# Transposes of the identity put into idle stretches of TensorE: in the local attentions, behind the second layer of block 1, and in the causal prologue

## The diff under test

It adds seven groups of `keep_warm`, in six places: 14 transposes behind step 0 and 6 inside step 1 of the local attention (the 14 in block 1 alone, the 6 in block 3 too; both in both layers), 38 behind the last `down` of block 1, 42 behind the projections of the causal block and 20 ahead of its first maxima, and 8 in the first key step ahead of the first scores. The 14 wait first for a semaphore (`unit`) for which the next transposes wait as well. Nothing else is changed.

```diff
@@ def step(i):
                     turn_p(i - 1, 0)
+                    if i == 1:
+                        keep_warm(nc, K, ps[:, 5, 0:P], 6)
                     turn_o(i - 2)
                     turn_p(i - 1, 1)
@@ for i in range(N): step(i)
                         pe.wait_ge(S["v_out"], TILE_BASE[L] + 2)
                         keep_warm(nc, K, ps[:, 7, 0:P], 14)
+                    if which == 0 and i == 0:
+                        pe.wait_ge(S["unit"], TILE_BASE[L + 1] - 1)
+                        keep_warm(nc, K, ps[:, 5, 0:P], 14)
@@ end of a layer
                 down(NGR - 1)
+                if which == 0 and l + 1 == DEPTH:
+                    keep_warm(nc, K, ps[:, 0, 0:P], 38)
@@ causal prologue
             quarter = MAX_BASE[1] // 4
+            keep_warm(nc, K, ps[:, 7, 0:P], 42)
             turn_next(FIRST_TURN[0])
             turn_next(FIRST_TURN[0] + 1)
             pe.wait_ge(S["c_bias"], 1)
             pe.wait_ge(S["c_biased"], NT // 4)
             pe.wait_ge(S["c_v"], NT // 4)
+            keep_warm(nc, K, ps[:, 5, 0:P], 20)
             for k, t in enumerate(FIRST_TURN):
@@ key steps
                 for unit in lots[0]:
                     max_unit(unit)
+                if s == 0:
+                    keep_warm(nc, K, ps[:, ACC, 0:P], 8)
                 if kt == 0:
                     pe.wait_ge(S["c_q"], HG * (n + 1))
                 score_pair(n, kt, 0)
```

## What the kernel has to compute

```
x = x + 0.5 * ffn(layernorm(x))      # block 1: 2 layers of: shift, q/k/v, l2norm, rotary,
                                     #   local attention (window 64), shift, layernorm, gated MLP
x = x + attn(layernorm(x))           # block 2: q/k/v, rotary, causal softmax over 2048 keys, projection
x = x + 0.5 * ffn(layernorm(x))      # block 3: the network of block 1 again
```

```
for l in range(2):                   # ffn
    q, k, v = split(shift_token(x) @ wqkv)
    q, k = rotary_xpos(l2norm(q) * qs, l2norm(k) * ksc)
    x = x + local_attention(q, k, v) @ wo
    a, g = split((layernorm(shift_token(x)) * lg + lb) @ w1 + b1)
    x = x + (a * gelu(g)) @ w2 + b2
```

## Where the time went without the edit

| what | value |
|---|---|
| measured time, median of 2 runs | 752.47 us (752.19 to 752.75) |
| the profiled execution: its own time | 736.62 us |
| its span, slowest core (core 7) | 734.8 us |
| spans of all cores | 730.5 to 734.8 us |
| mean granted clock of core 7 | 0.977 |
| TensorE busy | 661.3 us (90%) |
| VectorE busy | 495.2 us (67%) |
| ScalarE busy | 486.2 us (66%) |

### Its profile

The page is one execution under the profiler, slowest core; times in us unless marked ns, Lnnn a source line. Parts: engine busy times, 40 slices in busy tenths (PEclk is TensorE's granted clock), DMA queues, the critical chain, the costliest instruction groups (busy, mean ns, idle before and its releaser), DMA issues. The chain is left out here.

```text
span 734.8 us, 15649 instructions; the slowest of 8 cores (730.5 to 734.8 us)
## 1 busy us (share of the span) xinstructions
PE 661.3 (90%) x5761; PEld 443.7 (60%) x5761; DVE 495.2 (67%) x1108; ACT 486.2 (66%) x1292; POOL 197.9 (27%) x144
## 2 busy tenths in 40 slices
PE   3998899999989979999997778999999998888886
PEld 1435688885544458888655656555555545566464
DVE  3898988656459888874767879787878502633733
ACT  1878798884368879999543475556565685483672
POOL 0797554000519533320000422000000000730610
PEclk9999999999999999999998879999999999999999
DMA  4701333352010032323000500000000000040220
GB/s 124 209 1 58 87 89 87 89 139 97 0 30 0 10 106 83 94 87 89 1 1 3 167 1 0 1 1 1 1 1 1 1 1 1 2 133 18 56 60 11
DMA packets 27307, 35.71 MB, mean 49 GB/s; under 512 B 8456, under 2 KB 15840, under 8 KB 26592
## 3 DMA queue, kind: packets, MB, share of 16 engines
q1 hardware_dynamic: 27232, 34.71, 16.8%
HBM read 14.58 MB, written 0.20 MB: 20 GB/s over the span
## 5 line engine op out<-in xcount | busy, mean ns | idle before, releaser
L1568 DVE TENSOR_REDUCE c_mparts<-c_ps 128x1 f32<-128x512 f32 (+2 forms) x192 | 118.7, 654 | 31.2 <-PE c_ps L1778 17.9
L1683 ACT ACTIVATE c_pr<-c_ps 128x768 f32<-128x768 f32 (+2 forms) x128 | 93.1, 772 | 54.7 <-PE c_ps L1793 46.8
L927 ACT ACTIVATE sS<-ps,mx 128x128 f32<-128x128 f32 x304 | 107.4, 379 | 28.8 <-DVE mx L609 28.8
L485 POOL TENSOR_TENSOR ta<-qk,rc 128x1024 f32<-128x1024 f32 x32 | 75.5, 2359 | 91.7 <-DVE tb L348 75.2
L609 DVE TENSOR_REDUCE mx<-ps 128x4 f32<-128x512 f32 x76 | 48.9, 685 | 63.4 <-PE ps L1090 63.4
L1778 PE MATMUL c_ps<-c_kT,c_qmT 128*128 128x512 f32 (+2 forms) x192 | 84.8, 460 | 4.5 <-ACT c_qmT L1627 2.2
L1028 PE MATMUL ps<-wqkv,sS 128*128 128x512 f32 x152 | 74.7, 619 | 4.9 <-DMA qks<-in_k_scale 3.2
L1793 PE MATMUL c_ps<-c_qT,c_kT 128*128 128x384 f32 (+2 forms) x256 | 69.6, 357 | 1.4 <-ACT c_pr L1683 0.8
L927 ACT ACTIVATION_READ_ACCUMULATOR sS<-ps,mx 128x1 f32 x304 | 66.3, 218 | 0.0
L1778 PEld LDWEIGHTS c_ps<-c_kT,c_qmT 128*128 128x128 f32 x192 | 36.7, 196 | 41.4 <-DVE c_mparts L1568 34.5
L1108 PE MATMUL ps<-ident,sS 128*128 128x128 f32 x304 | 48.5, 282 | 11.7 <-ACT sS L927 7.8
(11 more groups left out here) (195 smaller groups left out, 1471.7 us busy)
## 6 DMA issues: line engine op xcount, KB each, us to landing
vs<-v SPq DMA_DIRECT2D x38, 256.0 KB, 2.4
ve<-v SPq DMA_DIRECT2D x76, 128.0 KB, 2.4
wqkv<-in_wqkv SPq DMA_DIRECT2D x4, 768.0 KB, 5.8
rc<-in_rope_cc SPq DMA_DIRECT2D x2, 1024.0 KB, 10.5
rs<-in_rope_s SPq DMA_DIRECT2D x2, 1024.0 KB, 13.8
w<-in_w SPq DMA_DIRECT2D x4, 341.0 KB
x_tok<-in_x SPq DMA_DIRECT2D x4, 256.0 KB, 8.1
ta<-in_local_mask SPq DMA_DIRECT2D x1, 1024.0 KB, 7.5
```

What stands on the lines that cost most here:

```text
L485: nc.gpsimd.tensor_tensor(by_head(ta[:, i % 2]), by_head(qk[:, i]), rc[:, i].rearrange("p z a d -> p z (a d)").rearrange("p z (o d) -> p z ...
L927: nc.scalar.activation(prob[:, p, s, :], ps[:, 2 + z, j * P:(j + 1) * P], ACT.Exp, bias=mx[:, p, s:s + 1], accum_out=rsum[:, p, s:s + 1]). ...
L1568: nc.vector.tensor_reduce(mparts[:, n % 2, HG * j + h, part:part + 1], ps[:, max_bank(unit), 0:width], AX_X, ALU.max).then_inc(S["c_max"], 1)
L1683: nc.scalar.activation(pr[:, step % 2, 2 * pair:2 * pair + 2, off:], ps[:, 2 * (unit % 2):2 * (unit % 2) + 2, off:QW], ACT.Exp, scale=floa ...
```

## Forecast, written ahead of the run

TensorE, at 1.2 GHz after its idle gaps, was taken to set the pace there, and to bound the key loop. Gains of 0.5, 1.0, 0.3, 0.8, 1.7 and 0.5 less 0.2 sum to 4.6 us: 747.9 us, range 744.5 to 751.5.

## Timing with the edit

Change in run time: -0.45%.

The changed kernel takes 733.85 us (median of 34 runs, from 732.42) against 737.75 us for the kernel before (33 runs, from 734.63). Run against run the ratio is 0.9955, with a 95% interval of 0.9938 to 0.9972: faster by 0.45%, some 3.3 us (0.0045 x 736.62). Left out of the ratio, though not of the medians, are slow runs such as the 752.19 and 752.75 us that stood ahead of the prediction: where the cores of such runs of the kernel before are on record (750 to 755 us), two cores of one die took some 750 us at a mean clock of 0.94 and most others some 732 us at 0.98.

A forecast was written before the change was run, and what follows sets the result against it.

The forecast's parts named there:

- The number to start from: Whole kernel: 747.9 us came from taking 4.6 us off 752.47 us, the median of two timed runs.
- TensorE sets the pace after its idle gaps, at half clock: At 70 to 71 and 425 to 430 us: TensorE at 1.2 GHz busy 4.29 of 5 us in the latter, VectorE 2.63.
- 38, 42 and 20 fit in their gaps: Block 2's begin and causal prologue: 38 take 4.4 of 4.60 us, 42 take 4.8 of 4.87, 20 some 2.3; nearly free.
- First maxima with the transposes ahead of them, 2.5 us: Causal prologue at full clock: transposes at 421.81 gain 0.8 us, first maxima 1.7 of up to 2.5.
- Begin of block 2, 0.3 us: Begin of block 2, where VectorE's layernorm ends last: full clock gives back 0.3 us.
- Begin of layer 0's attention, 0.5 us of gain: Layer 0, 3.4 us slow: full clock gives back 1.7 us, less 1.2 for late probabilities, is 0.5.
- layer 1, 1.0 us of gain: Layer 1's begin of attention, 3.1 us slow with a longer gap: 1.0 us gained.
- First key steps, 0.5 us at half chance: First key steps, 3.2 us slow: 1.3 us gained less 0.3, at half chance, 0.5.
- Block 3, 0.2 us lost: Block 3: the six small added transposes cost 0.2 us.
- The fear on the other side: The clock falls anyway a little later, pads at half speed take 0.23 us each and overrun their gaps: 754 us.

## Afterwards

### Why the prediction was right in direction and wrong in number

**The main cause.** The gain comes from the 42 transposes between the causal block's projections and the next transposes, where TensorE had idled 4.87 us. On all eight cores the clock had gone to 1.2 GHz inside that gap and stayed there for 10.2 us, and the transposes and first score maxima that followed paced VectorE at that clock. VectorE takes 15.18 us through the stage of the first maxima in the kernel before (mean of eight cores) and 12.23 us in the changed one. With the 42 alone it takes 12.3 us on seven of eight cores, and 13.8 on the one whose clock fell; with the 20 alone, which stand behind the gap's end, it takes 14.41 (mean of six cores). With the 42 and the 20 and nothing else the ratio is 0.9955, that of the whole change. The rest of the change cancels out: the transposes at the begins of the attentions lose 1.36 us (0.46 + 0.90), and the first key steps gain 1.20.

Step by step:

- **The number to start from: wrong.** The forecast of 747.9 us (744.5 to 751.5) took 4.6 us off 752.47, the median of two timed runs. The profile beside them gave 736.62 us for its own execution, and 33 runs have since given a median of 737.75. The changed kernel at 733.85 us lies far outside the range, and nearly all of that miss is this base: taken from 737.75, the same 4.6 us would have given 733.15. A profiled execution 16 us faster than both timed runs was a warning that the two were not typical.
- **TensorE sets the pace after its idle gaps, at half clock: right** in the causal prologue, where VectorE was busy only 2.63 us of 5 before and 3.95 us in the same stretch after.
- **38, 42 and 20 fit in their gaps: right.** They take 4.32, 4.75 and 2.35 us and leave 0.45 and 0.41 us of the 4.60 and 4.87 us gaps.
- **First maxima with the transposes ahead of them, 2.5 us: right, a little low.** Measured 2.95 us.
- **Begin of block 2, 0.3 us: wrong, nothing on the mean.** The stage takes 24.47 us after 24.46, and 24.54 with the 42 and the 20 and no 38. Where the clock holds, TensorE now waits 1.40 us for VectorE's layernorm, and seven cores take 24.3 us, which is 0.2 us gained; on the eighth the clock falls at 406.3 us, under the projections, and it takes 25.82.
- **Begin of layer 0's attention, 0.5 us of gain: wrong, 0.46 us lost.** And **layer 1, 1.0 us of gain: wrong, 0.90 us lost.** The forecast charged 1.2 us for late probabilities and set against it half of a slow stretch, as if each core had one and the transposes always prevented it.
  - The price is fixed. On a core at full clock layer 1's stage takes 27.8 us without the 14 and 28.8 with them, and layer 0's 23.4 and 24.4: 1.0 us on every core. Without the 14, but with the 6 in place, layer 1's stage is at 27.90 us; so the 14 are the cost and the 6 are free. The idle time of 1.8 us is not filled by the 14, since they wait for what ends it.
  - The slow stretch costs less than half of its length, and not on every core: up to 1.3 us in layer 0 (23.4 to 24.8 us for one of 3.4 us) and up to 1.5 in layer 1 (27.8 to 29.3 us).
  - In layer 0 the 14 did keep the clock up. It fell around them on none of the 16 cores profiled with them, and at that place on 29 of the 48 without them, five of these in the kernel before. Five of the 16 had a fall some 8 us later instead, for up to 0.3 us. What was saved was less than the fixed price all the same.
  - In layer 1 the fall came on four of eight cores in the kernel before, and in the changed kernel still on three, where the stage takes 30.4 us because the 14 themselves ran at half speed (2.96 instead of 1.75 us). The longer gap, by which the forecast gave layer 1 the larger gain, isn't there (1.79 us against 1.83), and its slow stretch was 3.4 us long and not 3.1.
- **First key steps, 0.5 us at half chance: low, 1.2 us** (13.40 to 12.20). All 24 cores profiled with the 8 take 12.2 us. So do five of eight with the 42 and the 20 only, and all eight with the 42 only. Of the 24 profiled without the 42 (the kernel before, the 14 and the 6 only, the 20 only) ten do, two of them in the kernel before. So a part seems to come with the faster prologue and not with the 8. Why fewer cores fall there is not settled; the 8 were not run by themselves.
- **Block 3, 0.2 us lost: wrong, nothing** (94.32 and 94.27 us); there the 6 stand in a wait for ScalarE as well (0.57 us on core 7 before, none after).

The stages sum to -3.1 us (0.46 + 0.90 - 0.13 + 0.01 - 2.95 - 0.10 - 1.20 - 0.05 + 0.00 - 0.05) against a forecast of 4.6 us of gain and 3.3 measured. The direction and the verdict within 2% hold; the gain was set too high by the two attention terms, partly offset by the key steps. The fear on the other side, a clock that falls all the same, came true in part: in layer 1 it slowed added transposes on three cores, and at the begin of block 2 it slowed the projections behind them on one.

### What to carry to other kernels

Filler work is free only where it can run before the event that ends the idle time. Behind that wait it may still keep TensorE's clock up, as in layer 0, but it is plain added work, here 1.0 us for 14 transposes on every core, and more than the clock gave back. Whether the 14 would pay ahead of their wait was not run. Fill the gap whose end is followed by work that TensorE itself paces, and check which engine ends the stage behind it: of three large groups the 42 earned 2.7 us by themselves (15.18 to 12.48), the 20 insured another 0.25, and the 38 kept the clock for a stage that VectorE set. Take the base of a forecast from the profiled execution when the few timed runs disagree with it.

### What the runs showed of the hardware

- Behind short gaps the granted clock fell on some cores of one program and not on others; at long ones it fell on all. Behind the gaps of 1.8 and 0.7 us in layer 1 it fell at once on four of eight cores of the kernel before (on two more some 8 us later), and on 19 of the 48 cores profiled with these gaps or with the second one filled. In or right behind a gap of 4.6 us at the end of block 1 it fell on all 40 cores profiled without the 38, and at the gap in the causal prologue, 4.2 to 5.6 us long and mostly 4.9, on all 24 profiled without the 42. The Trainium skill, "TensorE: Matmul & The Clock Gate", section "What's actually happening", says that "the default state is throttled, and activity releases the throttle" and that the number of slow matmuls differs from run to run of one kernel; the traces agree, with eight cores that differ under one program.
- A transpose of 128 x 128 fp32 takes 0.115 us at 2.4 GHz (3.44/30) and 0.22 us at 1.2 GHz (4.35/20), so filler issued after the clock has fallen costs nearly double.
- Places far behind a change can fall more often with it. With the 42 alone seven cores had a fall at about 616 us, at the change to block 3, and that stage took 25.23 us against 23.98, giving back 1.25 of the gain. Of the five kernels with the 42 it came on 18 of 40 cores (one of eight in the changed kernel), of the three without them on 1 of 24. Each kernel was profiled in one execution, and why it is so is not shown.
- On another chip the granted clock stood at a third level nearly all through block 3, on all eight cores in one run. Busy time by stretch of the kernel without the 14, core 0:

```profile
500.00:600.00 100.00, 98.73 (x654) 52.63 (x658) 58.16 (x105) 65.87 (x94) 0.00 (x0) 1.00 0.00 1
650.00:700.00 50.00, 45.77 (x327) 32.02 (x325) 23.15 (x63) 27.01 (x75) 16.32 (x16) 0.81 0.17 45
```

The same block took 99.81 us there on the mean of eight cores against 94.32. The Trainium skill, "TensorE: Matmul & The Clock Gate", section "Seeing it yourself", tells of a peak-current limiter that takes a whole die to 13 of 16 pulses. The 0.81 agrees with that. The whole die was not seen in every run: with the 20 alone, on the same chip, cores 0 to 3, 6 and 7 had the 0.81 in block 3 (mean clock from 0.918 to 0.964 over the whole run), and cores 4 and 5, of one die with 6 and 7, took the block at full clock but for one short fall (94.26 and 94.42 us against 99.4 to 100.0).
